# Eight-core two-layer transformer block: the calls of all engines in another order, and fewer filler products on TensorE

## What was changed

Same calls, sizes, buffers and semaphores; the lists of TensorE, ScalarE, VectorE and GpSimd are put in another order. The author found the order with six places assumed for gated values, and the kernel runs with ten as before. The unread products go from 115 to 93: at the start from 27 to 16, in passes 1 and 2 from 5 to 0, around the 4-bit passes in other places. ScalarE makes the high part of weight part 2 ahead of the router's exponential, where it was behind it. The `h` work of 4-bit pass 0 on VectorE (`fp4.dve_h`, `fp4.dve_h_scale`) moves from among the last slots of mixture pass 3 to behind `moe.dve_add(dve, 3)`. The diff, cut to the start, the end of retention in pass 1, the step from the mixture to the 4-bit passes, the end, and GpSimd:

```diff
@@ -1695,273 +1695,267 @@
     def pe_program(self, pe):
         moe, ret, fp4, diff, load, fp4w = self.moe, self.ret, self.fp4, self.diff, self.load, self.fp4w
         self.pe_first(pe)
-        self.pe_keep(pe, 7, 27)
+        self.pe_keep(pe, 7, 16)
         moe.pe_turn_x(pe, 0)
         self.pe_keep(pe, 7, 3)
         moe.pe_gate_up(pe, 0, 0)
+        moe.pe_gate_up(pe, 0, 1)
         moe.pe_logits(pe, 0)
-        moe.pe_gate_up(pe, 0, 1)
         moe.pe_gate_up(pe, 0, 2)
-        self.pe_keep(pe, 7, 2)
+        self.pe_keep(pe, 7, 3)
+        moe.pe_gate_up(pe, 0, 3)
         moe.pe_down(pe, 0, 0)
         moe.pe_down(pe, 0, 1)
-        moe.pe_gate_up(pe, 0, 3)
-        self.pe_keep(pe, 7, 6)
+        moe.pe_gate_up(pe, 0, 4)
+        self.pe_keep(pe, 7, 2)
+        moe.pe_gate_up(pe, 0, 5)
         moe.pe_turn_comb(pe, 0)
-        moe.pe_gate_up(pe, 0, 4)
+        moe.pe_gate_up(pe, 0, 6)
         moe.pe_weights(pe, 0)
         moe.pe_turn_x(pe, 1)
         moe.pe_down(pe, 0, 2)
-        moe.pe_gate_up(pe, 0, 5)
-        moe.pe_gate_up(pe, 0, 6)
+        moe.pe_down(pe, 0, 3)
         moe.pe_weights(pe, 2)
-        moe.pe_logits(pe, 1)
-        moe.pe_down(pe, 0, 3)
         moe.pe_gate_up(pe, 0, 7)
...
         moe.pe_down(pe, 1, 6)
         moe.pe_down(pe, 1, 7)
-        moe.pe_gate_up(pe, 1, 12)
+        moe.pe_down(pe, 1, 8)
         moe.pe_gate_up(pe, 1, 13)
-        moe.pe_down(pe, 1, 8)
+        moe.pe_down(pe, 1, 9)
+        ret.pe_turn_z(pe, 0)
         moe.pe_gate_up(pe, 1, 14)
+        ret.pe_out(pe, 0)
         moe.pe_gate_up(pe, 1, 15)
-        moe.pe_down(pe, 1, 9)
-        self.pe_keep(pe, 4, 2)
-        ret.pe_turn_z(pe, 0)
+        moe.pe_gate_up(pe, 1, 16)
         moe.pe_down(pe, 1, 10)
-        ret.pe_out(pe, 0)
         moe.pe_down(pe, 1, 11)
-        moe.pe_gate_up(pe, 1, 16)
         moe.pe_down(pe, 1, 12)
-        self.pe_keep(pe, 4, 1)
         moe.pe_down(pe, 1, 13)
-        self.pe_keep(pe, 4, 1)
+        moe.pe_down(pe, 1, 14)
         moe.pe_turn_x(pe, 2)
-        moe.pe_down(pe, 1, 14)
         moe.pe_down(pe, 1, 15)
         moe.pe_down(pe, 1, 16)
         moe.pe_logits(pe, 2)
+        moe.pe_turn_y(pe, 1)
         moe.pe_gate_up(pe, 2, 0)
-        moe.pe_turn_y(pe, 1)
...
         moe.pe_gate_up(pe, 3, 15)
         moe.pe_gate_up(pe, 3, 16)
-        moe.pe_down(pe, 3, 4)
-        fp4.pe_gate(pe, 0, 0)
-        moe.pe_down(pe, 3, 5)
-        moe.pe_down(pe, 3, 6)
-        fp4.pe_up(pe, 0, 0)
-        moe.pe_down(pe, 3, 7)
         moe.pe_down(pe, 3, 8)
         moe.pe_down(pe, 3, 9)
-        fp4.pe_gate(pe, 0, 1)
         moe.pe_down(pe, 3, 10)
         moe.pe_down(pe, 3, 11)
         moe.pe_down(pe, 3, 12)
+        fp4.pe_turn_x(pe, 0)
         moe.pe_down(pe, 3, 13)
-        fp4.pe_up(pe, 0, 1)
         moe.pe_down(pe, 3, 14)
         moe.pe_down(pe, 3, 15)
         moe.pe_down(pe, 3, 16)
-        self.pe_keep(pe, 4, 3)
+        fp4.pe_gate(pe, 0, 0)
         moe.pe_turn_y(pe, 3)
-        self.pe_keep(pe, 4, 24)
+        fp4.pe_up(pe, 0, 0)
+        fp4.pe_old(pe, 0)
+        self.pe_keep(pe, 4, 2)
+        fp4.pe_gate(pe, 0, 1)
+        fp4.pe_up(pe, 0, 1)
+        self.pe_keep(pe, 4, 12)
         fp4.pe_turn_x(pe, 1)
         self.pe_keep(pe, 4, 3)
         fp4.pe_gate(pe, 1, 0)
         fp4.pe_up(pe, 1, 0)
         fp4.pe_gate(pe, 1, 1)
         fp4.pe_up(pe, 1, 1)
+        self.pe_keep(pe, 4, 9)
         fp4.pe_turn_h(pe, 0, 0)
+        fp4.pe_old(pe, 1)
+        self.pe_keep(pe, 4, 5)
         fp4.pe_turn_h(pe, 0, 1)
-        fp4.pe_old(pe, 0)
         fp4.pe_down(pe, 0, 0)
+        self.pe_keep(pe, 4, 3)
         fp4.pe_down(pe, 0, 1)
-        self.pe_keep(pe, 4, 6)
+        self.pe_keep(pe, 4, 2)
         diff.pe_turn_x(pe, 0)
-        fp4.pe_old(pe, 1)
+        fp4.pe_turn_h(pe, 1, 0)
...
         fp4.pe_gate(pe, 3, 0)
         fp4.pe_up(pe, 3, 0)
         fp4.pe_gate(pe, 3, 1)
-        self.pe_keep(pe, 4, 5)
+        self.pe_keep(pe, 4, 3)
         fp4.pe_up(pe, 3, 1)
-        self.pe_keep(pe, 4, 18)
+        fp4.pe_old(pe, 3)
+        self.pe_keep(pe, 4, 20)
         fp4.pe_turn_h(pe, 2, 0)
-        fp4.pe_old(pe, 3)
         fp4.pe_turn_h(pe, 2, 1)
...
@@ -1973,142 +1967,142 @@
     def act_program(self, act):
         moe, ret, fp4, diff, load, fp4w = self.moe, self.ret, self.fp4, self.diff, self.load, self.fp4w
         load.act_load(act)
+        load.act_fc1_hi(act, 0)
         load.act_sel(act, 0)
-        load.act_fc1_hi(act, 0)
         moe.act_xt(act, 0)
         moe.act_x_hi(act, 0)
+        load.act_sel(act, 1)
         load.act_fc1_hi(act, 1)
         moe.act_gelu(act, 0, 0)
         moe.act_gelu(act, 0, 1)
+        moe.act_gelu(act, 0, 2)
+        load.act_fc1_hi(act, 2)
         moe.act_exp(act, 0)
-        moe.act_gelu(act, 0, 2)
         moe.act_gelu(act, 0, 3)
-        load.act_fc1_hi(act, 2)
+        load.act_fc1_hi(act, 3)
         moe.act_comb(act, 0)
-        load.act_fc1_hi(act, 3)
-        load.act_sel(act, 1)
         moe.act_gelu(act, 0, 4)
         moe.act_x_hi(act, 1)
         load.act_fc1_hi(act, 4)
-        moe.act_xt(act, 1)
...
@@ -2156,215 +2150,214 @@
         moe, ret, fp4, diff, load, fp4w = self.moe, self.ret, self.fp4, self.diff, self.load, self.fp4w
         moe.dve_fill(dve)
         moe.ln.dve_stats(dve, 0)
+        load.dve_half_bias(dve)
         moe.ln.dve_scale(dve, 0)
         moe.dve_x_lo(dve, 0)
         moe.dve_logits(dve, 0)
-        load.dve_centre(dve)
-        moe.dve_mark(dve, 0)
         moe.dve_gate(dve, 0, 0)
         load.dve_fc2_scale(dve)
+        load.dve_centre(dve)
         moe.dve_gate(dve, 0, 1)
         moe.ln.dve_stats(dve, 1)
+        moe.dve_mark(dve, 0)
+        moe.dve_gate(dve, 0, 2)
         moe.dve_choose(dve, 0)
         moe.dve_parts(dve)
+        moe.dve_gate(dve, 0, 3)
         moe.ln.dve_scale(dve, 1)
-        moe.dve_gate(dve, 0, 2)
-        moe.dve_gate(dve, 0, 3)
         moe.dve_weigh(dve, 0, 2)
         moe.dve_weigh(dve, 0, 3)
         moe.dve_gate(dve, 0, 4)
-        moe.dve_weigh(dve, 0, 4)
         moe.dve_gate(dve, 0, 5)
         moe.dve_gate(dve, 0, 6)
-        moe.dve_weigh(dve, 0, 5)
-        moe.dve_logits(dve, 1)
         moe.dve_gate(dve, 0, 7)
-        moe.dve_weigh(dve, 0, 6)
-        load.dve_centre_values(dve)
         moe.dve_gate(dve, 0, 8)
-        moe.dve_weigh(dve, 0, 7)
-        fp4w.dve_down_scale(dve)
...
-        moe.dve_weigh(dve, 3, 7)
-        moe.dve_weigh(dve, 3, 8)
+        moe.dve_weigh(dve, 3, 11)
         moe.dve_gate(dve, 3, 14)
-        moe.dve_weigh(dve, 3, 9)
-        moe.dve_weigh(dve, 3, 10)
-        moe.dve_weigh(dve, 3, 11)
-        moe.dve_gate(dve, 3, 15)
+        fp4.dve_x_round(dve, 0)
         moe.dve_weigh(dve, 3, 12)
-        fp4.dve_h(dve, 0, 0)
         moe.dve_weigh(dve, 3, 13)
         moe.dve_weigh(dve, 3, 14)
+        moe.dve_gate(dve, 3, 15)
+        moe.dve_gate(dve, 3, 16)
         moe.dve_weigh(dve, 3, 15)
-        moe.dve_gate(dve, 3, 16)
         moe.dve_weigh(dve, 3, 16)
-        fp4.dve_h(dve, 0, 1)
-        fp4.dve_h_scale(dve, 0)
         moe.dve_add(dve, 3)
         fp4.dve_stats(dve, 1)
-        fp4.dve_h_divide(dve, 0, 0)
+        fp4.dve_h(dve, 0, 0)
         fp4.dve_x_absmax(dve, 1)
         fp4.dve_x_divide(dve, 1)
+        fp4.dve_h(dve, 0, 1)
+        fp4.dve_x_round(dve, 1)
+        fp4.dve_h_scale(dve, 0)
+        fp4.dve_h_divide(dve, 0, 0)
         fp4.dve_h_divide(dve, 0, 1)
-        fp4.dve_x_round(dve, 1)
+        fp4.dve_h(dve, 1, 0)
         fp4.dve_h_round(dve, 0)
+        fp4.dve_h(dve, 1, 1)
         fp4.dve_h_out(dve, 0, 0)
-        fp4.dve_h(dve, 1, 0)
+        fp4.dve_h_scale(dve, 1)
         fp4.dve_h_out(dve, 0, 1)
-        fp4.dve_h(dve, 1, 1)
...
@@ -2419,23 +2413,23 @@
         moe.ln.pool_rstd(pool, 0)
         load.pool_fc1_lo(pool, 0)
         load.pool_fc1_lo(pool, 1)
+        load.pool_fc1_lo(pool, 2)
         moe.ln.pool_rstd(pool, 1)
-        load.pool_fc1_lo(pool, 2)
         load.pool_fc1_lo(pool, 3)
         load.pool_fc1_lo(pool, 4)
         load.pool_fc1_lo(pool, 5)
-        fp4w.pool_down_divide(pool)
         ret.ln.pool_rstd(pool, 0)
```

More of the change, by code:

```diff
@@ L1714, in pe_program @@
         moe.pe_down(pe, 0, 2)
-        moe.pe_gate_up(pe, 0, 5)
-        moe.pe_gate_up(pe, 0, 6)
+        moe.pe_down(pe, 0, 3)
         moe.pe_weights(pe, 2)
-        moe.pe_logits(pe, 1)
-        moe.pe_down(pe, 0, 3)
         moe.pe_gate_up(pe, 0, 7)
         moe.pe_gate_up(pe, 0, 8)
+        moe.pe_gate_up(pe, 0, 9)
+        moe.pe_gate_up(pe, 0, 10)
+        moe.pe_gate_up(pe, 0, 11)
+        moe.pe_gate_up(pe, 0, 12)
+        moe.pe_gate_up(pe, 0, 13)
         moe.pe_weights(pe, 4)
@@ L1726, in pe_program @@
         moe.pe_down(pe, 0, 6)
[L1727 to L1731, removed]
+        moe.pe_logits(pe, 1)
+        moe.pe_down(pe, 0, 7)
         moe.pe_gate_up(pe, 0, 14)
-        moe.pe_down(pe, 0, 7)
+        moe.pe_gate_up(pe, 0, 15)
+        moe.pe_gate_up(pe, 0, 16)
         moe.pe_down(pe, 0, 8)
```

(182 more changed lines are left out.)

199 lines of the change are left out of this document (81 added, 118 removed).

## The program it belongs to

```python
# x: (16, 256, 128) f32
x = x + 0.5 * moe(layernorm(x))        # 15 experts, top 3, and 2 shared slots of 128
x = x + retention(layernorm(x))        # 8 heads of 16, decay, xpos, gated, normed
x = x + 0.5 * moe(layernorm(x))        # the same weights again
x = x + 0.5 * fp4_ffn(layernorm(x))    # 4-bit rounding of x, of h and of the weights
x = x + differential(layernorm(x))     # softmax over heads, two halves, lambda
x = x + 0.5 * fp4_ffn(layernorm(x))    # the same weights again

# moe, for all tokens and all experts
h = einsum('td,efd->etf', xt, fc1_w) + fc1_b[:, None, :]
xh, g = h[..., :F], h[..., F:]
a = gelu(g) * xh * geglu_mult[:, None, :]
y = einsum('etd,te->td', einsum('etf,edf->etd', a, fc2_w) + fc2_b[:, None, :], comb)
```

## The kernel as it stood

| | before |
|---|---|
| time, median of 3 runs | 205.61 us (205.4 to 207.35) |
| profiled execution: time | 205.63 us |
| profiled execution: span of the slowest core | 203.8 us (cores: 199.9 to 203.8) |
| granted TensorE clock, mean by core | 0.992 to 1.000 |
| PE busy | 191.9 us (94%), 1162 matmuls |
| VectorE (DVE) busy | 151.6 us (74%) |
| ScalarE (ACT) busy | 101.9 us (50%) |
| GpSimd (POOL) busy | 35.8 us (18%) |
| unread products on PE (L1689) | 115 |
| chain that ended last | PE 53%, DVE 25%, issue 8%, ACT 8%, POOL 4% |

### One profiled run, no edit

One profiled execution on the slowest core, in us unless ns is written; L12 is line 12 of the kernel. 1 busy time (PEld: TensorE's weight loads), 2 busy tenths in 40 slices (PEclk: granted clock), 3 DMA queues, 4 the chain that ended last, 5 costly groups with the idle time before them and its releaser, 6 DMA issues.

```text
span 203.8 us, 3436 instructions; the slowest of 8 cores (199.9 to 203.8 us)
## 1 busy us (share of the span) xinstructions
PE 191.9 (94%) x1162; PEld 144.8 (71%) x1162; DVE 151.6 (74%) x433; ACT 101.9 (50%) x225; POOL 35.8 (18%) x38
## 2 busy tenths in 40 slices
PE   7999999997999889999999899998999999999984
PEld 2476888885878558877868798863558998665463
DVE  2166689555599798599797779798888699486990
ACT  3199658448413357953426856504434613355243
POOL 1325750012005411612610100001000200110000
PEclk9999999999699999999999999999999999999999
DMA  6899781058200000560000073000000000000001
GB/s 115 247 270 332 219 157 43 2 96 184 113 0 5 0 0 0 134 258 0 5 0 2 3 251 138 2 0 0 0 3 0 0 3 0 0 2 5 0 0 51
DMA packets 5734, 13.44 MB, mean 66 GB/s; under 512 B 635, under 2 KB 2645, under 8 KB 5717
## 3 DMA queue, kind: packets, MB, share of 16 engines
q1 hardware_dynamic: 5573, 13.12, 23.5%
q10 hardware_dynamic: 144, 0.11, 0.2%
HBM read 12.90 MB, written 0.32 MB: 65 GB/s over the span
## 4 chain that ended last, share of the span: by engine, by line
PE 53%; DVE 25%; issue 8%; ACT 8%; POOL 4%; DVEq 0%; ACTq 0%
PE bank L662 9%; PE bank L1689 6%; PE bank L1503 5%; PE bank L81 4%; PE bank L83 3%; PE bank L82 3%; DVE moe_act L637 3%; POOL ret_y_rstd L939 3%; PE bank L1307 3%; PE bank L1382 2%; PE bank L591 2%; DVE moe_gated L624 2%; PE bank L876 2%; PE bank L1316 2%; DVE diff_products L1549 2%
## 5 line engine op out<-in xcount | busy, mean ns | idle before, releaser
L611 ACT ACTIVATE moe_gelu<-bank,small 128x256 f32<-128x256 f32 x68 | 31.5, 476 | 24.3 <-PE bank L83 24.2
L81 PE MATMUL bank<-moe_xh,fc1h 128*128 128x256 f32 x126 | 40.9, 325 | 0.5 <-DVE moe_gated L624 0.2
L662 PE MATMUL bank<-moe_act,fc 128*128 128x256 f32 x136 | 36.7, 389 | 1.0 <-DVE moe_act L637 1.0
L82 PE MATMUL bank<-moe_xh,fc1l 128*128 128x256 f32 x126 | 35.8, 284 | 0.0
L83 PE MATMUL bank<-moe_xl,fc1h 128*128 128x256 f32 x126 | 35.7, 283 | 0.0
L624 DVE SCALAR_TENSOR_TENSOR moe_gated<-bank,small,moe_gelu 128x256 f32<-128x256 f32 x60 | 28.0, 478 | 7.5 <-ACT moe_gelu L611 7.0
L1689 PE MATMUL bank<-ones 128*128 128x512 bf16 x115 | 31.3, 409 | 1.1 <-DVE moe_chosen L435 1.1
L662 PEld LDWEIGHTS bank<-moe_act,fc 128*128 128x128 f32 x136 | 23.3, 189 | 8.1 <-DVE moe_act L637 2.8
L637 DVE SCALAR_TENSOR_TENSOR moe_act<-moe_weights,small,moe_gated 128x256 f32<-128x256 f32 x54 | 25.8, 496 | 3.5 <-issue 2.2
L81 PEld LDWEIGHTS bank<-moe_xh,fc1h 128*128 128x128 f32 x126 | 24.3, 193 | 3.7 <-issue 1.6
L82 PEld LDWEIGHTS bank<-moe_xh,fc1l 128*128 128x128 f32 x126 | 24.3, 193 | 0.8 <-issue 0.5
(11 more groups left out here) (249 smaller groups left out, 313.0 us busy)
## 6 DMA issues: line engine op xcount, KB each, us to landing
moe_weights<-spread_weights SPq DMA_DIRECT2D x10, 640.0 KB, 8.6
load_fc<-in_fc1T SPq DMA_DIRECT2D x3, 384.0 KB, 9.1
fc<-in_fc2T SPq DMA_DIRECT2D x3, 256.0 KB, 9.4
load_fc<-in_fc1T SPq DMA_DIRECT2D x2, 256.0 KB, 5.1
load_fc<-in_fc1T SPq DMA_DIRECT2D x1, 512.0 KB, 9.3
ret_rope<-in_rope SPq DMA_DIRECT2D x1, 512.0 KB, 7.9
moe_weights<-spread_weights SPq DMA_DIRECT2D x1, 512.0 KB, 8.0
ret_attn_w<-in_attnW SPq DMA_DIRECT2D x1, 384.0 KB, 8.9
```

The costliest lines, as they stand in the source:

```text
L81: pe.matmul(out, w_hi, x_hi, start=start, stop=False)
L82: pe.matmul(out, w_lo, x_hi, start=False, stop=False)
L611: act.activation(self.GS[:, g % self.GATES, :], self.gx_banks[g % 3][:, 0:CN], ACT.Gelu, bias=self.env.b1[:, i, 1:2]).then_inc(self.gelu_d ...
L662: pe.matmul(y, env.fc2[:, i * P:(i + 1) * P], self.A[:, g % self.ACTS, :], start=(i == 0), stop=(i == SLOTS - 1)).then_inc(self.y_step, 1)
```

## On the chip

Run time went up by 1.2%.

| | before | after |
|---|---|---|
| time, median of 20 runs each | 205.48 us | 208.46 us |
| ratio to before, 95% interval | | 1.0124 [1.0096, 1.0152] |
| profiled execution: time | 205.63 us | 208.43 us |
| profiled execution: span of the slowest core | 203.8 us | 206.6 us (core 3; cores 200.1 to 206.6) |
| mean granted clock by core | 0.992 to 1.000 | 0.964 to 0.991 |

The ratio leaves out executions that ended over 1.5% above the fastest one of the same kernel or with one half of the chip slow (7 of the 20 of the changed kernel), while the medians in microseconds are over all executions.

A forecast was written before the change was run, and what follows sets the result against it. TensorE was taken to bound the mixture passes, with VectorE and the way from engine to engine behind it. The terms summed as 205.6 - 1.2 - 1.3 + 1.3 = 204.4 us, with a range of 201.3 to 207.6 us.

The forecast's parts named there:

- The start gains 2.3 us, of which I count 1.2.: Kernel start: removing 11 fast unread products saves 2.3 us, first transposes near 7.5 us; counted as -1.2 us.
- ScalarE may wait for weight part 2 and hold the router back.: Start: weight part 2's 384 KB transfer takes about 9 us, landing near 15 us, so ScalarE may wait, delaying the router.
- Passes 1 and 2 gain 1.3 us.: Mixture passes 1 and 2: five unread products (1.0 us) go and retention's 2.9 us GpSimd step is better covered; -1.3 us.
- The step to the 4-bit passes loses 1.3 us.: Mixture to 4-bit passes: h work now stands behind the addition while VectorE waits for the last down product; +1.3 us.
- The slower-side rival: ScalarE's wait eats the start, router 1.5 us later, 4-bit step costs 2.7 us: 209.8 us; slower by over 1%: 0.20.

The follow-up runs named there:

- the first hole filled: Changed kernel plus 7 unread products ahead of the second transposes of pass 0, where TensorE waits for the held norm; 206.00 us, ratio 0.9971 to the kernel before.
- both holes filled: Changed kernel plus 7 unread products ahead of pass 0's second transposes and 6 ahead of pass 2's turn of the router's result; 205.96 us, ratio 0.9998 to before.

## Looking back

### Why the prediction was wrong

The main cause of the 1.2% is TensorE's clock in the first mixture pass, and the step of the prediction that failed is the one that it took without a reason: that every term could be added up at the full clock, with a wait costing no more than its own length. On core 3 of the profiled execution, its slowest, ScalarE hands weight part 3 to GpSimd 0.06 us after VectorE has begun the norm of the second sequence. GpSimd's subtraction (17.23 to 19.59 us) holds the norm, which takes 2.77 us in place of 0.60 us; TensorE, whose next call needs the norm, stands for 1.4 us; and then the granted clock is 0.51 for 6.7 us (1.2 GHz in place of 2.4 GHz). In the executions compared, 102 of 104 core records show a lowered mean clock, against 23 of 192 before. Filling TensorE's wait with 7 unread products (products of ones whose result nobody uses), the norm still held, took the ratio from 1.0124 to 0.9971 (that one over five of ten executions; 1.001 by the medians of all); having ScalarE make part 3 behind the router's result, so that nothing holds this norm, took it to 0.9987. On core 3 the clock is worth 3.0 us and the held norm 0.9 us; over the eight cores of the profile the clock is worth 1.5 to 4.5 us in this pass.

Point by point:

- **"The start gains 2.3 us, of which I count 1.2."** The gain exists: with 16 in place of 27 unread products as the only edit, the old order runs at 0.9943 [0.9904, 0.9982], and cores at the full clock end 1.4 us sooner, near the 1.2 us counted. In the full change none of it arrives. Pass 0's addition comes at 41.5 us on the least lowered core, against 39.7 us on the best core before.
- **"ScalarE may wait for weight part 2 and hold the router back."** Wrong step, though the router was held back. The part had landed: the copy ran at 12.05 us with no idle time ahead of it. I had taken the median landing time of 9 us of three transfers for this one. The edge that mattered was the next one: an earlier ScalarE copy lets GpSimd begin earlier, and GpSimd's work then lies over VectorE's. A VectorE step on two numbers per partition took 1.28 us that way, and VectorE's share of the router's weights, listed behind it, was ready at 16.86 us. In the old order with 16 unread products, whose first transposes came at 7.20 us against 7.48 us, it was ready at 14.24 us on the same core. Part of these 2.6 us is the order itself, as the router's product now stands behind one slot more; the runs don't split it.
- **"Passes 1 and 2 gain 1.3 us."** Right in direction at the full clock, and of this size only on the quicker cores. In the run with part 3 behind the router's result, on its best core against the best core before, from the addition of pass 0 to that of pass 1 it is 32.1 us (38.95 to 71.07) against 34.7 us (39.72 to 74.42); from there to retention's addition in pass 2, 26.6 us against 25.8 us. Together -1.8 us. On the slower core of a pair at the full clock (core 1 of that run, core 2 before) the same stretch takes 61.9 us against 62.4 us, -0.5 us. This order also has a hole in pass 2, where TensorE waits 1.2 us for retention's queries, and with the new order from pass 1 on alone five of eight cores fell to half speed at 84 to 91 us; that kernel ran at 1.0077 [1.0033, 1.0120]. Its slowest core kept the full clock and waited 4.2 us for the router's weights, so the clock is not all of that loss.
- **"The step to the 4-bit passes loses 1.3 us."** Wrong in size. On the same two quicker cores, from retention's second addition to the addition of pass 3 the new order takes 30.7 us against 32.4 us, and from there to the last addition 66.3 us against 64.5 us: -1.7 and +1.7, a sum of nothing (on the two slower cores +0.3 us). I had priced what was added behind the pass in full and what left it as less.
- **What the sum lacked.** Every term took the clock as full. The five unread products that the new order drops in passes 1 and 2 were counted as 1.0 us saved, and holes only as their own length. The hole of 1.4 us cost 3.0 us more through the clock. The slower-side rival named the start and the router, not this.

With the terms as measured at the full clock on the quicker cores (-1.4 at the start, -1.8, 0) one would reach 202.3 us. The runs don't reach it. With part 3 made behind the router's result, and so without the held norm of the second sequence, the quicker core of a pair (0/1, 2/3, 4/5, 6/7) ends at 197.8 us against 200.1 us before, -2.3 us and not -3.2 us: the addition of pass 0 comes only 0.8 us sooner on the best core (38.95 us against 39.72 us), as VectorE has the router's weights no earlier (16.78 us against 16.14 us). With the first hole filled it is 197.9 us. The slower core of a pair gains only 0.8 us. Its VectorE waits 2.8 to 3.4 us for the router's weights with both holes filled, where the quicker one waits 0 to 0.8 us; before, it is 0.2 to 2.0 us on the slower and 0 to 1.4 us on the quicker ones. That the two cores of a pair are in each other's way at that transfer would fit, but no run here isolates it.

The Trainium skill, page "SBUF — State Buffer", section "SBUF: two separate sides", says that some VectorE instructions and those of GpSimd need one shared port pair, an exclusive lock held for a whole instruction, so that the other one blocks and doesn't merely slow down. This trace agrees: L133 ended 0.02 us behind GpSimd's instruction, and the first of the two L145 0.09 us behind it. By the recorded starts, though, that L145 began 0.06 us ahead of the GpSimd instruction and was still the one that waited. The Trainium skill, page "TensorE: Matmul & The Clock Gate", section "What's actually happening", names two levels only, 1.2 and 2.4 GHz; the windows here agree: 22 to 24 us of the changed kernel's core 3 has 0.50, and 28 to 40 us has 1.00.

Open: why three of eight cores still fell to half speed at 22 us when the norm was not held. A shorter pause is left there, but on all eight cores (core 3, which kept the clock, is busy 1.52 of the 2 us from 20 to 22 us, where the run with the hole filled has 2.00). Why two or three cores fall at about 51 us in several of these kernels, the one before among them, is open too, and so is why the pause of 1.2 us in pass 2 lets the clock fall on five cores of one kernel and on none of another. Which core falls differs from one execution to the next.

### What to carry to other kernels

When an order is changed, look at each wait that it newly gives TensorE, and at where useless filler covered one before: a wait of 1.4 us cost 1.5 to 4.5 us more through the clock, and 7 unread products in it removed that. When ScalarE or a transfer feeds GpSimd earlier, check which VectorE instructions it will then lie over, tiny ones included. Judge by the slowest core: an order that takes 2.2 us off the quicker core of each pair can leave the time as it was.

### What the runs showed of the hardware that I had not expected

- A VectorE `TENSOR_SCALAR` on 2 numbers per partition took 1.28 us while GpSimd subtracted two SBUF tensors, and 0.17 us with GpSimd free. A pair of 128x128 ones took 2.77 us in place of 0.60 us, and it was the first of the two, begun 0.06 us ahead of GpSimd by the record, that took 2.51 us:

```profile
17.17 2.51 DVE L145 TENSOR_SCALAR moe_ln_xn<-X,moe_ln_meanvar,moe_ln_rstd 128x128 f32<-128x128 f32 x1
```

- The same hold was there before, at the norm of the first sequence, on five of eight cores, and cost nothing, as TensorE was in its unread products until 8.3 us or later. Core 1 before:

```profile
5.59 1.27 POOL L248 TENSOR_TENSOR fc1l<-load_fc,fc1h 128x512 fp32r<-128x512 f32 x1
5.66 1.54 DVE L145 TENSOR_SCALAR moe_ln_xn<-X,moe_ln_meanvar,moe_ln_rstd 128x128 f32<-128x128 f32 x2 [0.89 <-POOL moe_ln_rstd L138]
```

- Other VectorE instructions on one PSUM and one SBUF operand were not held: two `moe_gated` steps took 0.88 us together (22.04 us) while GpSimd was busy from 21.72 us on.
- The two cores of a pair at the full clock, with the same program and the same data sizes, end 2.3 us apart before (200.1 and 202.4 us, medians) and 3.7 us apart in the new order with the first hole filled (197.9 and 201.6 us).
